# Norm sums, centred values and squares issued in halves, and the last norms placed anew, in a four-layer conditioned sequence kernel

### What does this kernel compute?

```python
# layer 0
n = x * rsqrt(mean(square(x)) + EPS);  h = n * (w * (1 + t @ tw.T))
x = x + softmax(rope(q) @ rope(k).T / 8) @ v @ Wo.T
x = x + (silu(h2 @ Wg.T) * (h2 @ Wu.T)) @ Wd.T
# layer 1
x = x + attn(_ln(x) * (scale1 + 1) + shift1) * gamma1
x = x + (gelu_tanh((_ln(x) * (scale2 + 1) + shift2) @ Wfc1.T + bfc1) @ Wfc2.T + bfc2) * gamma2
# layer 2
mu = mean(x);  var = mean(square(x - mu))
h = (x - mu) * rsqrt(var + LN_EPS) * (1 + scale) + shift
x = x + (softmax(masked scores of h) @ v) @ Wo.T
# layer 3
y = gelu(x_by_expert @ W1 + b1) @ W2 + b2
hn = _layernorm(y, ln_g, ln_b) * (1 + scale) + shift
x = x + silu(hn) @ out_W + out_b
```

### What does the change do?

Three steps of each norm (`nsum`, `nsub`, `nsq`) now exist once for each half of the four chunks, so that each half can have a position. The lists of positions in `PLACE` get more entries, and the entries of the norms from unit 158 on are changed. In the sorted order, all of the last half's norm up to its squares' first sum now stands ahead of the final pass of the half before it, and the first half's last products, which used to begin between the last half's mean and variance, stand behind both final passes.

```diff
@@ -33,15 +33,15 @@
     "up end": [35.46, 52.243, 66.405, 84.262, 100.699, 123.295, 147.706, 163.582],
     "m norm": [17.582, 33.706, 50.292, 66.056, 81.912, 97.369, 120.398, 147.186],
     "m final": [19.712, 35.985, 52.119, 68.347, 84.357, 99.967, 122.714, 149.477],
-    "a norm": [3.377, 19.79, 36.916, 52.263, 68.634, 84.488, 101.708, 116.342, 131.609, 150.183, 165.05],
-    "a final": [7.866, 24.462, 39.555, 55.564, 72.704, 88.512, 104.539, 119.432, 134.701, 153.576, 168.822],
+    "a norm": [3.377, 19.79, 36.916, 52.263, 68.634, 84.488, 101.708, 116.342, 131.609, 150.183, 164.038],
+    "a final": [7.866, 24.462, 39.555, 55.564, 72.704, 88.512, 104.539, 119.432, 134.701, 153.576, 168.93],
     "trig": [3.589, 20.401, 35.517],
     "out": [17.616, 33.486, 49.609, 65.605, 81.749, 97.151, 113.474, 129.833, 145.534, 161.755, 177.973, 191.6,
-        194.901],
-    "first": [137.43, 169.55, 179.31, 193.854, 198],
-    "z norm": [141.577, 174.923, 183.064, 198.2, 202.6],
-    "z final": [144.398, 176.596, 185.493, 201.6, 205.384],
-    "last": [145.545, 178.406, 187.993, 204.573, 209.491],
+        194.705],
+    "first": [137.43, 169.635, 179.31, 193.854, 198.087],
+    "z norm": [141.577, 174.923, 183.064, 198.2, 201.446],
+    "z final": [144.398, 176.596, 185.493, 204.08, 205.384],
+    "last": [145.545, 178.406, 187.993, 205.459, 209.491],
     "q0 first": [-0.458, 0.616],
     "k0 first": [-0.054, 2.293, 1.626, 3.239],
     "q0": [-0.46, 1.879, 2.452],
@@ -56,14 +56,14 @@
     "out 2": [-0.233, -0.229, 0.066, 0.655],
     "experts": [0.513, 0.533, 1.635, 1.133, 0.603],
     "experts of one": [0.1, 0.5, 0.9, 0.875, 0.856],
-    "z parts of one": [0.057, 0.541, -0.395, -0.359],
-    "z stats of one": [-0.631, 1.464, 1.458, 1.5, 2.246],
-    "z stats": [-0.298, 0.784, 0.657, 1.406, 2.27],
-    "z parts": [0.874, 2.977, 2.496, 0.743],
-    "last step": [0.67, 1.463],
-    "a stats": [0.101, 1.202, 1.42, 1.791, 2.61],
-    "m stats": [-0.005, 1.086, 0.904, 1.25, 1.935],
-    "a parts": [0.997, 0.01, 0.02, 0.03],
+    "z parts of one": [0, -0.786, 0.002, 0.003],
+    "z stats of one": [-0.423, -0.423, 1.886, 1.458, 1.458, 1.5, 1.5, 2.246],
+    "z stats": [-0.298, -0.298, 0.784, 0.657, 0.657, 1.406, 1.406, 2.27],
+    "z parts": [3.696, 2.977, 2.579, 0.743],
+    "last step": [0.67, 0.474],
+    "a stats": [0.101, 0.101, 1.31, 1.42, 1.42, 1.791, 1.598, 2.652],
+    "m stats": [-0.005, -0.005, 1.086, 0.92, 0.904, 1.25, 1.163, 1.935],
+    "a parts": [1.109, 0.01, 0.128, 0.03],
     "a parts 0": [0, -0.073, 0.02, 0.449],
     "m parts": [0, 0.01, 1.323, 0.145],
     "m parts 0": [0, 0.01, 0.02, 0.03],
@@ -342,17 +342,21 @@
     def stats(self, i):
         u = None
         if centred(i):
-            self.add("nsum", i)
-            yield
+            for half in (0, 1):
+                self.add("nsum", i, half)
+                yield
             u = self.dp.take()
             self.add("nmean", i, u)
             yield
-        self.add("nsub", i, u)
+        self.add("nsub", i, 0, u)
+        yield
+        self.add("nsub", i, 1, u)
         if u is not None:
             self.dp.give(u)
         yield
-        self.add("nsq", i)
-        yield
+        for half in (0, 1):
+            self.add("nsq", i, half)
+            yield
         self.banked("nvar", i)
         yield
 
@@ -1232,26 +1236,28 @@
                         r.then_inc(*d_ada.up(j))
                     dp.done(u, d_ada, 4 * i + 3)
                 elif kind == "nsum":
-                    i, src = a[0], source(a[0])
-                    e.wait_ge(*source_ready(i))
-                    e.wait_ge(*stats_read(norm_before[i]))
+                    (i, half), src = a, source(a[0])
                     sp = norm_span(i)
-                    e.tensor_tensor(T[:, 0, sp], src(0), src(1), ALU.add).then_inc(*d_sum.up(i, 1))
-                    for c in (2, 3):
+                    if half == 0:
+                        e.wait_ge(*source_ready(i))
+                        e.wait_ge(*stats_read(norm_before[i]))
+                        e.tensor_tensor(T[:, 0, sp], src(0), src(1), ALU.add).then_inc(*d_sum.up(i, 1))
+                    for c in ((2, 3) if half else ()):
                         e.wait_ge(*d_sum.of(i, c - 1))
                         e.tensor_tensor(T[:, 0, sp], T[:, 0, sp], src(c), ALU.add).then_inc(*d_sum.up(i, c))
                 elif kind == "nsub" and centred(a[0]):
-                    i, u = a
+                    i, half, u = a
                     e.wait_ge(*p_tot.of(i))
                     e.wait_ge(*p_ada.of(ADA_GROUPS - 1))
                     sp = norm_span(i)
-                    for c in range(4):
+                    for c in (2 * half, 2 * half + 1):
                         e.tensor_tensor(Y[:, c, sp], source(i)(c), dp.buf(u)[:, sp], ALU.subtract).then_inc(*d_sub.up(i, c))
-                    dp.done(u, d_sub, i, 3)
+                    if half:
+                        dp.done(u, d_sub, i, 3)
                 elif kind == "nsq":
-                    i, = a
+                    i, half = a
                     sp = norm_span(i)
-                    for c in (1, 2, 3):
+                    for c in ((2, 3) if half else (1,)):
                         e.wait_ge(*a_sq.of(i, c))
                         e.wait_ge(*d_sq.of(i, c - 1))
                         e.tensor_tensor(T[:, 0, sp], T[:, 0, sp], T[:, c, sp], ALU.add).then_inc(*d_sq.up(i, c))
```

More of the change, by code:

```diff
@@ L510, in attention @@
             x, y = PLACE["a norm"][k], PLACE["a final"][k]
-            self.over(self.stats(i), [x + z for z in (PLACE["a stats"] if centred(i) else (0, 0.65, 1.65))])
+            self.over(self.stats(i), [x + z for z in (PLACE["a stats"] if centred(i) else (0, 0, 0.65, 0.65, 1.65))])
             self.over(self.final(i), [y + z for z in (PLACE["a parts"] if centred(i) else PLACE["a parts 0"])])
@@ L524, in mlp @@
         x, y = PLACE["m norm"][q], PLACE["m final"][q]
-        self.over(self.stats(i), [x + z for z in (PLACE["m stats"] if L else (0.05, 0.65, 1.55))])
+        self.over(self.stats(i), [x + z for z in (PLACE["m stats"] if L else (0.05, 0.05, 0.65, 0.65, 1.55))])
         self.over(self.final(i), [y + z for z in (PLACE["m parts"] if L else PLACE["m parts 0"])])
```

### What does the profiler show before the change?

One profiled execution on the slowest core, in us unless ns is written; L12 is line 12 of the kernel. 1 busy time (PEld: TensorE's weight loads), 2 busy tenths in 40 slices (PEclk: granted clock), 3 DMA queues, 4 the chain that ended last, 5 costly groups with the idle time before them and its releaser, 6 DMA issues.

```text
span 2049.5 us, 35240 instructions
## 1 busy us (share of the span) xinstructions
PE 1906.1 (93%) x12880; PEld 1505.6 (73%) x12880; DVE 1115.2 (54%) x3184; ACT 1027.4 (50%) x2474; POOL 794.7 (39%) x1094
## 2 busy tenths in 40 slices
PE   5789999999999999999899989989999999978987
PEld 3568777888888878887778777768876778745565
DVE  5755535644553365345664676574554674466353
ACT  3543423433343344443555465555567465468665
POOL 4556662111124243235667544326331432233220
PEclk8899999999999999999999999999999999998988
DMA  7346667555544545444445433533433424322311
GB/s 255 104 134 226 233 234 268 180 196 180 177 163 170 181 140 172 154 156 151 140 169 191 159 115 139 181 108 116 154 119 139 150 108 166 133 78 68 124 63 52
DMA packets 98795, 314.84 MB, mean 154 GB/s; under 512 B 11584, under 2 KB 13376, under 8 KB 97088
## 3 DMA queue, kind: packets, MB, share of 16 engines
q1 hardware_dynamic: 98624, 312.58, 44.3%
HBM read 242.55 MB, written 66.58 MB: 151 GB/s over the span
## 4 chain that ended last, share of the span: by engine, by line
PE 75%; DVE 10%; POOL 5%; issue 4%; ACT 4%; DMA 1%; SPq 0%; POOLq 0%; DVEq 0%; ACTq 0%
PE B L194 68%; PE B L197 6%; DVE FB L215 2%; POOL R L212 1%; DVE SS L218 1%; DVE T L212 1%; POOL SS L209 1%; ACT SS L200 1%; POOL FB L212 1%; DVE FB L212 1%; DMA ST<-in_wpack 1%; DVE PT L206 1%; DVE HA L215 1%; POOL W L212 1%; ACT FB L200 1%
## 5 line engine op out<-in xcount | busy, mean ns | idle before, releaser
L209 POOL TENSOR_SCALAR SS<-SS,NM 128x256 f32<-128x256 f32 (+1 forms) x640 | 290.7, 473 | 748.5 <-DVE NM L224 748.2
L194 PE MATMUL B<-HM,W 128*128 128x512 f32 x2304 | 537.7, 393 | 8.3 <-DVE HM L215 5.4
L194 PEld LDWEIGHTS B<-HM,W 128*128 128x128 f32 x2304 | 434.7, 190 | 104.2 <-issue 5.1
L194 PE MATMUL B<-G,W 128*128 128x512 f32 x1536 | 393.2, 406 | 9.3 <-POOL W L212 4.3
L194 PEld LDWEIGHTS B<-G,W 128*128 128x128 f32 x1536 | 286.6, 192 | 77.9 <-issue 10.7
L200 ACT ACTIVATE SS<-SS,NM 128x256 f32<-128x256 f32 (+1 forms) x512 | 240.5, 471 | 120.4 <-DVE NM L218 119.9
L194 PE MATMUL B<-HA,W 128*128 128x512 f32 x864 | 224.5, 411 | 7.7 <-DVE HA L212 4.8
L197 PE MATMUL B<-ident,SS 128*128 128x128 f32 x1152 | 177.8, 291 | 35.7 <-POOL SS L209 29.9
L194 PEld LDWEIGHTS B<-HA,W 128*128 128x128 f32 x864 | 166.5, 197 | 46.9 <-issue 7.6
L212 DVE TENSOR_TENSOR G<-FB,G 128x512 fp32r<-128x512 f32 x128 | 100.7, 787 | 162.4 <-ACT G L200 162.3
L197 PEld LDWEIGHTS B<-ident,SS 128*128 128x128 f32 x1152 | 128.3, 146 | 71.9 <-issue 39.4
(11 more groups left out here) (109 smaller groups left out, 2656.7 us busy)
## 6 DMA issues: line engine op xcount, KB each, us to landing
W<-kept SPq DMA_DIRECT2D x357, 512.0 KB, 4.2
kept<-W SPq DMA_DIRECT2D x119, 512.0 KB, 4.6
ST<-in_wpack SPq DMA_DIRECT2D x139, 256.0 KB, 2.9
Y<-in_adaw SPq DMA_DIRECT2D x12, 1024.0 KB, 6.4
FB<-FB SPq DMA_DIRECT2D x52, 64.0 KB, 2.8
X<-in_xT SPq DMA_DIRECT2D x1, 3072.0 KB, 13.8
out_xT<-X SPq DMA_DIRECT2D x12, 256.0 KB, 2.1
FB<-in_pos SPq DMA_DIRECT2D x4, 256.0 KB, 5.4
```

What stands on the lines that cost most here:

```text
L194: return self.real.matmul(*a, **k) if self.real is not None else self
L209: return self.real.tensor_scalar(*a, **k) if self.real is not None else self
```

### What were the times without the change?

| | |
|---|---|
| median of 3 runs | 2055.78 us (2050.82 to 2056.23) |
| profiled execution, own time | 2051.57 us |
| its span | 2049.5 us |
| TensorE matmul busy | 1906.1 us, 93% |
| TensorE weight load busy | 1505.6 us, 73% |
| VectorE busy | 1115.2 us, 54% |
| ScalarE busy | 1027.4 us, 50% |
| GpSimd busy | 794.7 us, 39% |
| mean granted TensorE clock | 0.963 |
| chain that ended last, by engine | PE 75%, DVE 10%, POOL 5%, issue 4%, ACT 4%, DMA 1% |

### What was expected?

TensorE, 93% busy, was taken to bound the kernel, so only its idle places behind a norm could pay. 2.3 + 1.7 = 4.0 us off 2055.8 gave 2051.8 us, range 2045 to 2058 us.

### Faster or slower?

New time over old: 0.9963, so close to no change.

The changed kernel took 2045.22 us (median of 20 runs, 2040.35 to 2055.72) against 2054.34 us (20 runs, 2048.51 to 2061.12). The ratio, estimated from all these runs, is 0.9963, with a 95% interval of 0.9954 to 0.9973: faster by 7.6 us, between 5.5 and 9.5. (The medians alone are 9.1 us apart, inside that interval.)

The account below looks back on a forecast made before the run.

Parts of the forecast that it names:

- The halves and small shifts: Most position-table entries: halves of a sum still issue back to back, squares' sums move a fraction of a unit; gain nothing.
- The end: Last half's norm: copy some 4.3 us earlier, less 2.6 us for 12 more matmuls and lower clock; gains 1.7 us.
- The last attention norm: Sums one unit earlier end TensorE's 2.83 us broadcast wait; 2.8 us less some 0.5 us from VectorE, about 2.3 us.
- The strongest way to a slower kernel: Last attention norm's sums delay a softmax; 8 us idle halves the end's clock; 3 us each, 2062 us; slower: chance 0.07.

### Why the prediction came true in direction and was short in size

The prediction was 4.0 us off 2055.8, so 2051.8 us in a range of 2045 to 2058, with most of the chance on a difference within 0.3%. Measured were 7.6 us (5.5 to 9.5), or 0.37%, and a median of 2045.22 us, at the lower edge of the range and in the outcome to which I had given a chance of 0.28. The main cause of the outcome is the last attention norm, begun one unit earlier: with that alone the kernel took 2049.64 us against 2055.70, ratio 0.9969 (0.9954 to 0.9983), 6.4 us faster (3.5 to 9.5). The new order of the end alone gave 3.1 us (0 to 6.4). The split into halves alone gave nothing: ratio 1.0001 (0.9986 to 1.0016).

- **The halves and small shifts are worth nothing.** Right, as far as the timing can tell, which is 3 us either way. Two halves of a sum that stand at one position are issued back to back, whatever the table's length.
- **The end gains 1.7 us: 4.3 us for the earlier copy, less 2.6 us for 12 more matmuls behind the broadcast and for the clock.** Right in each term. From the end of the last experts' matmuls to the broadcast went 12.4 us before (2022.73 to 2035.16) and 8.1 us after (2028.76 to 2036.85), 4.3 us less; the matmuls behind it went from 84 in 11.04 us to 96 in 13.57 us, 2.5 us more. Over eight profiles the end was 1.9 us shorter with the new order.
- **The last attention norm gains 2.3 us: 2.8 us for the wait at the broadcast, less 0.5 us for sums that now stand ahead of a softmax.** This is the term that was mis-sized. The wait at the broadcast went as forecast: it was 2.83 us before and is nothing after, and when the norm was early but variance and power were put back, it was there again with 3.15 us. The stretch of 300 matmuls around the norm then took 47.72 us instead of 44.76, and the whole kernel was 2.9 us (-1.0 to 6.8) faster than before, where the whole norm moved gave 6.4 us (3.5 to 9.5); these two intervals overlap. By waits the sum was nearly right: where both profiles have a granted clock of 0.89 in the stretch, it takes 47.50 us before and 44.76 us with the norm moved, 2.7 us less. But that is in part luck, as several terms that I had not counted cancel. The transposes of the softmaxes wait 4.5 us for GpSimd instead of 0.8 us, where I had 0.5 us more: 1.3 us of it follows the earlier sums, 2.4 us stands right behind the broadcast, whose wait is gone. Against this the wait at the variance matmuls went from 1.62 to 0.30 us, that at the first projection from 2.44 to 1.63 us, and two waits of 0.9 and 0.8 us for VectorE went.
- **What the step left out is TensorE's clock in that stretch.** I took the profile of before for its usual state. Its second profile, and those of two kernels that leave the norm in its place, have a granted clock of 0.77 there and 51.1 us; the three profiles with the whole norm moved have 0.85 to 0.89 and 44.8 to 45.4 us. The mean of 0.77 over 51.1 us means 23.5 us at 1.2 GHz, that of 0.89 over 44.8 us means 10 us. From 51.1 to 44.8 us, idle time falls by only 1.2 us (10.9 to 9.7), and the busy time of the same 300 matmuls by 5.2 us (40.2 to 35.0): the larger part is clock. Some of it is given back in the 1000 matmuls behind the stretch. From the start of the stretch to the end of these, the three profiles with the norm moved took 198.0 us in the mean and the four with the old norm 202.1, so 4.1 us less. With 1.9 us at the end this makes 6.0 us, inside the measured 5.5 to 9.5 us.
- **The strongest way to a slower kernel** was an early sum that delays a softmax and an idle piece of 8 us at the end, with 3 us for each. The first cost 1.3 us. The second was misread: between the last experts' matmuls and the broadcast TensorE waits 1.95, 2.61 and 1.02 us after the change, with small matmuls between, and it was before the change that it stood for 6.26 us in one piece. The granted clock of the whole end was 0.87 in seven of eight profiles, with either order.

The Trainium skill, page TensorE: Matmul & The Clock Gate, section "What's actually happening", states that the throttled clock is the default state and that activity releases it. If short waits count in this, an order with less idle time should hold the clock better. The stretch agrees only in part: with 9.3 to 9.7 us idle the granted clock was 0.85 to 0.89, and with 10.9 us idle it was 0.77, but the first profile of the kernel before had 12.6 us idle and 0.89.

Not settled: that the moved norm is what keeps the clock up rests on three profiles against four, of which one had the high clock with the old order. Nor was it tried whether the sums' move or the mean's brings the part of the norm's gain that is not the power's: it is 3.4 us by the stretch (51.1 to 47.7), all of it clock, and the timing with the power late alone does not exclude zero. The kernel with the norm alone also has its final pass and the first experts of that block 0.1 unit later, which was not tried by itself.

### What carries over to other kernels?

A wait of TensorE that ends at another engine's tiny result (here a power of 4 numbers per partition) was removed here by issuing its whole chain a step earlier: the power itself took 1.0 us, but the copy ahead of it stood behind 2.5 us of other work in VectorE's queue, and the power behind 1.3 us of GpSimd's. Look at what waits next: here 2.0 us of a new wait for GpSimd followed at once, so not all of the 2.8 us was won at that place. In a stretch where TensorE waits often, one profile does not give its length: look at the granted clock, and take a second profile before the gain is sized. When the profiled executions contradict the medians, align the traces by the matmul's number and compare stretches.

### What did the runs show of the hardware?

The same instructions took different times in two executions, at a mean granted clock of 0.97 and 0.98. These are the windows from the start to matmul 11200 in the two profiles of the kernel before:

```profile
0.00:1779.95 1779.95, 1684.19 (x11201) 1352.50 (x11205) 979.19 (x2709) 854.38 (x2031) 724.45 (x960) 0.97 0.48 166
```

```profile
0.00:1770.64 1770.64, 1675.59 (x11201) 1347.45 (x11205) 978.02 (x2709) 854.16 (x2031) 723.21 (x960) 0.98 0.48 166
```

The second is 9.3 us shorter, with 8.6 us less of matmul busy time, and VectorE, ScalarE and GpSimd within 1.3 us; over 35 runs the kernel before took from 2045.86 to 2064.36 us. I had not expected a scatter larger than the whole effect. The Trainium skill, page TensorE: Matmul & The Clock Gate, section "What's actually happening", calls the number of slow matmuls at a kernel's start run-variable for the same kernel. These two windows show a difference of that kind over the first 11,200 matmuls.

Nor had I expected the clock to fall in a stretch in which no single wait of TensorE was above 2.6 us: in the kernel with the halves alone the stretch around the last attention norm had 0.77, with these waits as the longest from 1791 to 1843 us (what waited, for what: us in total, times, longest us):

```profile
PE B L197 <- POOL R L212: 2.5, 1, 2.5
PE B L194 <- ACT GF L200: 2.1, 2, 1.8
PE B L194 <- issue: 1.9, 1, 1.9
PE B L194 <- DVE CX L212: 1.6, 1, 1.6
```
